# GRU solved by turns: the steps of h and of r*h made and multiplied in two halves of their rows

### What does this kernel compute?

```python
x = x + _L0_cond_ref(x, cond, ...)            # shared expert + 2 of 8 routed experts
# GRU, with video = cond, seq = x
xz = jnp.einsum('btd,de->bte', seq, W_z)      # xr, xh likewise with W_r, W
vz = video @ C_z + b_z                        # vr, vh likewise
def step(h, xs):
    xzt, xrt, xht = xs
    z = jax.nn.sigmoid(xzt + h @ U_z + vz)
    r = jax.nn.sigmoid(xrt + h @ U_r + vr)
    hh = jnp.tanh(xht + r * h @ U + vh)
    h_new = (1.0 - z) * h + z * hh
    return (h_new, h_new)
_, out_t = jax.lax.scan(step, h0, xs)         # 2048 steps, B = 2, E = 512
x = x + out
```

### Which lines change?

In turns 4 to 6 each step of h, and each step of r*h, is written by two VectorE instructions, for row blocks 0 and 1 and for row blocks 2 and 3, each of which counts up the semaphore. TensorE waits for the first half, multiplies the two row blocks of it into all four output blocks (8 matmuls), waits for the second half, and multiplies that (8 matmuls). The number of matmuls stays the same.

```diff
--- before.py
+++ after.py
@@ -41,6 +41,8 @@
 FINE = TURNS - 1 - EXACT
 RESETS = (1, 3, 4, 5)
 LOW = 2048.0
+HALVES = 2
+BY_HALF = (slice(0, KD // HALVES), slice(KD // HALVES, KD))
 R, Z, C = range(3)
 ROW = CH + 2
 CHECKS = FINE + 1
@@ -1381,10 +1383,10 @@
 
             @block.tensor
             def _(pe):
-                def add(to, weights, columns):
+                def add(to, weights, columns, rows=range(KD)):
 
                     for m in range(KD):
-                        for k in range(KD):
+                        for k in rows:
                             ins = nc.tensor.matmul(to[:, m, :], weights[:, k, m * P:(m + 1) * P], columns[:, k, :],
                                                    start=False, stop=m == KD - 1 and k == KD - 1,
                                                    skip_group_check=True)
@@ -1424,8 +1426,6 @@
                                 pe.wait_ge(guess_loaded[b], 2 * 16 * (c + 1))
                             elif k <= EXACT:
                                 pe.wait_ge(rh_done[b], c * EXACT + k)
-                            else:
-                                pe.wait_ge(rh_step_done[b], c * FINE + k - EXACT)
                             step = guess_rh[b][:] if k == 0 else rh16[b][:] if k <= EXACT else rh_step(b, k)
                         elif k == 0:
                             pe.wait_ge(guess_loaded[b], 2 * 16 * (c + 1))
@@ -1433,9 +1433,14 @@
                         elif k <= EXACT:
                             pe.wait_ge(h_done[b], n)
                             step = before(h16[b])
-                        else:
-                            pe.wait_ge(h_step_done[b], c * FINE + k - EXACT)
-                            step = h_step(b, k)
+                        if k > EXACT:
+
+                            made, step = (rh_step_done, rh_step(b, k)) if gate == C else (h_step_done, h_step(b, k))
+                            pe.wait_ge(made[b], HALVES * (c * FINE + k - EXACT - 1) + 1)
+                            add(bank[b][gate], g.u_hi[:, gate], step, range(KD // HALVES))
+                            pe.wait_ge(made[b], HALVES * (c * FINE + k - EXACT))
+                            add(bank[b][gate], g.u_hi[:, gate], step, range(KD // HALVES, KD)).then_inc(done[b], 1)
+                            return
                         add(bank[b][gate], g.u_hi[:, gate], step).then_inc(done[b], 1)
 
                     def low(b, gate, turns):
@@ -1530,7 +1535,7 @@
 
                 def square_steps(c, k):
                     for b in streams:
-                        act.wait_ge(rh_step_done[b], c * FINE + k - EXACT)
+                        act.wait_ge(rh_step_done[b], HALVES * (c * FINE + k - EXACT))
                     nc.scalar.activation(square[:, k - EXACT - 1], steps[:, k - EXACT - 1], ACT.Square,
                                          accum_out=g.left[:, k - EXACT - 1, bass.ds(c, 1)]).then_inc(squared, 1)
 
@@ -1665,13 +1670,15 @@
                             nc.vector.tensor_tensor(product(b, k)[:], r[b][:], before(state(b, k - 1)), ALU.mult
                                                     ).then_inc(rh_made[b], 1)
                             dve.wait_ge(rh_made[b], c * (FINE - 1) + k - EXACT)
-                            nc.vector.tensor_tensor(rh_step(b, k), product(b, k)[:],
-                                                    rh16[b][:] if k == EXACT + 1 else product(b, k - 1)[:],
-                                                    ALU.subtract).then_inc(rh_step_done[b], 1)
+                            for rows in BY_HALF:
+                                nc.vector.tensor_tensor(rh_step(b, k)[:, rows], product(b, k)[:, rows],
+                                                        (rh16 if k == EXACT + 1 else products[(k - 1 - EXACT) % 2])[b][:, rows],
+                                                        ALU.subtract).then_inc(rh_step_done[b], 1)
                         else:
-                            dve.wait_ge(h_step_done[b], c * FINE + k - EXACT)
-                            nc.vector.tensor_tensor(rh_step(b, k), r[b][:], h_step(b, k), ALU.mult
-                                                    ).then_inc(rh_step_done[b], 1)
+                            for half, rows in enumerate(BY_HALF):
+                                dve.wait_ge(h_step_done[b], HALVES * (c * FINE + k - EXACT - 1) + half + 1)
+                                nc.vector.tensor_tensor(rh_step(b, k)[:, rows], r[b][:, rows], h_step(b, k)[:, rows], ALU.mult
+                                                        ).then_inc(rh_step_done[b], 1)
 
                     if k in RESETS:
                         for b in streams:
@@ -1706,9 +1713,10 @@
                                                           ).then_inc(begun[b], 1)
                             else:
                                 free(k + 1)
-                                nc.vector.tensor_tensor(h_step(b, k + 1), before(state(b, k)),
-                                                        before(h16[b] if k == EXACT else state(b, k - 1)), ALU.subtract
-                                                        ).then_inc(h_step_done[b], 1)
+                                for rows in BY_HALF:
+                                    nc.vector.tensor_tensor(h_step(b, k + 1)[:, rows], before(state(b, k))[:, rows],
+                                                            before(h16[b] if k == EXACT else state(b, k - 1))[:, rows],
+                                                            ALU.subtract).then_inc(h_step_done[b], 1)
                         if k + 1 < TURNS and k + 1 not in RESETS:
                             reset_states(b, k + 1)
 
```

### What did one profiled run look like?

The page is one execution under the profiler, slowest core; times in us unless marked ns, Lnnn a source line. Parts: engine busy times, 40 slices in busy tenths (PEclk is TensorE's granted clock), DMA queues, the critical chain, the costliest instruction groups (busy, mean ns, idle before and its releaser), DMA issues. The chain is left out here.

```text
span 2068.6 us, 41662 instructions
## 1 busy us (share of the span) xinstructions
PE 1873.7 (91%) x16645; PEld 1590.8 (77%) x16645; DVE 1229.2 (59%) x2034; ACT 963.4 (47%) x1639; POOL 189.7 (9%) x243
## 2 busy tenths in 40 slices
PE   6899999999998999968998988888888888888886
PEld 5688888888877888836776767888888888888785
DVE  5562333323336555544555546888888888888887
ACT  5410111101115555532354245777777777777776
POOL 0037400000000111141221100000000000000000
PEclk9999999999999999989999999999999999999999
DMA  7487611011125444446675643111111111111112
GB/s 275 186 323 260 237 41 41 5 36 41 41 65 190 153 152 153 136 172 237 217 246 185 210 166 103 63 61 61 61 61 61 61 61 61 61 61 61 61 61 71
DMA packets 144135, 248.08 MB, mean 120 GB/s; under 512 B 43110, under 2 KB 80486, under 8 KB 138171
## 3 DMA queue, kind: packets, MB, share of 16 engines
q1 hardware_dynamic: 125578, 186.46, 26.8%
q0 software_dynamic: 18480, 60.57, 8.2%
HBM read 131.91 MB, written 115.08 MB: 119 GB/s over the span
## 5 line engine op out<-in xcount | busy, mean ns | idle before, releaser
L1388 PE MATMUL gate_b<-steps,u_hi 128*128 128x128 f16 x4096 | 254.8, 219 | 76.5 <-DVE steps L1709 72.3
L1388 PEld LDWEIGHTS gate_b<-steps,u_hi 128*128 128x128 f16 x4096 | 230.4, 98 | 96.5 <-DVE steps L1709 85.6
L1633 DVE TENSOR_TENSOR_SCAN h_b<-keep_b,gain_b 128x520 f32<-128x520 f32 (+1 forms) x224 | 278.1, 1242 | 15.5 <-DVE gain_b L1690 3.0
L621 DVE TENSOR_TENSOR work<-work,sh_factor 128x512 f32<-128x512 f32 x64 | 44.0, 688 | 347.1 <-PE sh_factor L417 327.1
L468 ACT ACTIVATE work<-sh_up 128x512 f32<-128x512 f32 x64 | 38.3, 598 | 445.1 <-PE sh_up L417 445.1
L1388 PE MATMUL gate_b<-h_b,u_hi 128*128 128x128 f16 x2560 | 166.5, 219 | 13.9 <-DVE h_b L1633 11.0
L1388 PEld LDWEIGHTS gate_b<-h_b,u_hi 128*128 128x128 f16 x2560 | 147.2, 97 | 35.8 <-DVE h_b L1633 32.8
L1085 PE MATMUL in_bank<-in_x_lo,w_hi 128*128 128x512 f32 x384 | 152.9, 398 | 0.0
L1129 ACT ACTIVATE shares_kept<-in_bank,gate_bias 128x512 f32<-128x512 f32 x48 | 32.9, 685 | 189.7 <-PE in_bank L1086 175.7
L922 DVE TENSOR_TENSOR hidden_parts<-rt_x_turn,hidden_parts 128x512 fp32r<-128x512 f32 x71 | 49.1, 692 | 102.1 <-ACT hidden_parts L879 102.1
L1551 ACT ACTIVATE x_cols<-gate_b 128x512 f32<-128x512 f32 x128 | 76.5, 597 | 68.6 <-PE gate_b L1388 68.6
(11 more groups left out here) (257 smaller groups left out, 4367.1 us busy)
## 6 DMA issues: line engine op xcount, KB each, us to landing
share_in_b<-input_shares SPq DMA_DIRECT2D x34, 768.0 KB, 6.9
input_shares<-shares_kept SPq DMA_DIRECT2D x24, 1024.0 KB, 4.5
x_sorted<-work SPq DMA_DIRECT2D x1, 18432.0 KB, 48.0
x_cols<-x_sorted SPq DMA_DIRECT2D x71, 256.0 KB, 2.6
routed_rows<-x_cols POOLq DMA_DIRECT2D x71, 256.0 KB, 2.4
work<-in_x_dram SPq DMA_DIRECT2D x8, 1024.0 KB, 5.8
work<-in_x_dram POOLq DMA_DIRECT2D x32, 256.0 KB, 3.1
shared_t<-x_cols SPq DMA_DIRECT2D x8, 1024.0 KB, 5.3
```

Source lines behind the costliest of these rows:

```text
L621: nc.vector.tensor_tensor(hidden[j % 2], bent[j % 2], factor[j % 2][:], ALU.mult).then_inc(hid_step, 1)
L1388: ins = nc.tensor.matmul(to[:, m, :], weights[:, k, m * P:(m + 1) * P], columns[:, k, :], start=False, stop=m == KD - 1 and k == KD - 1, s ...
L1633: return nc.vector.tensor_tensor_scan(flat(to), flat(keep), flat(gain), 0.0, ALU.mult, ALU.add)
```

### How fast was the old version?

| what | before |
|---|---|
| median of 3 runs (lowest to highest) | 2073.39 us (2072.81 to 2074.5) |
| the profiled execution's own time; its span | 2070.41 us; 2068.6 us |
| granted TensorE clock, mean | 0.979 |
| busy: TensorE matmul (PE) | 1873.7 us, 91% of the span |
| busy: VectorE (DVE) | 1229.2 us, 59% |
| busy: ScalarE (ACT) | 963.4 us, 47% |
| busy: GpSimd (POOL) | 189.7 us, 9% |

### What happened to the run time?

The edit saved 0.51% of the run time.

The changed kernel took 2063.1 us (median of 5 runs, 2062.62 to 2065.4) beside 2072.94 us for the kernel before: ratio 0.9949, 95% interval 0.9938 to 0.9959. It is 9.8 us faster. The profiled execution took 2062.91 us over a span of 2061.2 us, at a mean granted clock of 0.978.

The account below looks back on a forecast made before the run. Where the change acts, VectorE and TensorE were taken to alternate, TensorE idle 72.3 us for steps of h. Turns of -0.27, -0.12 and -0.25 us sum to -0.64 us, times 16: -10 us, mostly kept: 2064 us, range 2058 to 2071.

Parts of the forecast that it names:

- The first half is there 0.26 to 0.27 us sooner and the second comes in time.: Steps in each chunk's last three turns: eight matmuls of a half need about 0.5 us, whole product ends 0.27 us sooner.
- A split instruction costs VectorE 0.08 us.: VectorE, 12 added instructions a chunk: a full step occupies it about 0.60 us, a half about 0.34 us; +0.08 us per split.
- Turn 4 -0.27, turn 5 -0.12, turn 6 -0.25 us.: Path through each chunk's last three turns: changes per turn from TensorE's shorter waits less split costs, -0.64 us a chunk.
- Extra waits inside a group of matmuls may cost TensorE something.: TensorE's matmul groups, split by a second wait: an unsized reason to keep only most of the -10 us.
- sum of -10 us: Whole kernel: -0.64 us a chunk, times 16 chunks, of which the forecast kept most.
- The account of turn 5: Second stream's reset gate waits for its step: -0.27, less 0.08 for the earlier split step and 0.07 for a split product: -0.12 us.
- The strongest way to slower: VectorE sets the pace throughout: 12 instructions at 0.08 us over 16 chunks add 15 us, about 2089 us; slower 0.08.

### Why was the prediction right, and what it left out?

The forecast was 2064 us, 0.45% faster; the kernel took 2063.1 us, ratio 0.9949 (0.9938 to 0.9959).

The main cause of the gain: in turns 4 to 6 TensorE starts on the first half of a step of h 0.28 us sooner (0.48 us after VectorE begins the step, before 0.76 us), on that of a step of r*h 0.27 us sooner (0.48 instead of 0.75 us, in turn 5), and the chain from there to the next chunk is 0.64 us shorter, 49.88 instead of 50.52 us a chunk, 16 times. With the same halves, but with TensorE waiting for both of them, a chunk took 50.88 us and the kernel became 0.31% slower than the one before (0.19 to 0.43%). So the earlier start brings 1.00 us a chunk, and making halves costs 0.36 us of it.

Point by point:

- "The first half is there 0.26 to 0.27 us sooner and the second comes in time." A half took 0.42 us instead of 0.69 us, and TensorE's start moved by 0.28 us. The Trainium skill, VectorE: DVE Perf Modes, in the section The TRN2 errata, gives (N+151)/0.96 ns for a float32 tensor_tensor add of N elements, checked there at 512 and 2048; an estimate by it for 256 is 424 ns. The trace agrees, with 422 ns.
- "A split instruction costs VectorE 0.08 us." Measured 0.06 to 0.07 us: what follows starts 0.67 us after a pair, where it started about 0.61 us after a whole step. The two halves overlap: two of 0.42 us end 0.76 us after the first began. The Trainium skill, VectorE: DVE Perf Modes, in the same section, says that many small tiles pay the latency exposed between instructions once per tile; if the 151 cycles of its formula are taken for that price, an estimate is 157 ns for a split. The trace shows less than half of that here.
- "Turn 4 -0.27, turn 5 -0.12, turn 6 -0.25 us." Measured -0.27, -0.13 and -0.25 us. In turn 6 the product follows the step at 0.67 us instead of 0.73 us, since its first half needs only the step's first half, as forecast.
- "Extra waits inside a group of matmuls may cost TensorE something." This step missed. 16, 32 and 48 matmuls took 1.07, 1.96 and 2.84 to 2.85 us with the wait in the middle, and 1.07, 1.96 and 2.84 to 2.95 us before. The forecast kept back about 0.6 us of its sum of -10 us for this.
- The account of turn 5 spoke of the second stream's reset gate alone, and of the product's halves as a cost of 0.07 us. It left out a second path to the end of the turn, through the first stream's product and candidate, which comes as late. With h in halves and the product whole, that path decides: the candidate's matmuls waited 0.60 us for the product, turn 5 took 0.13 us more than before instead of 0.13 us less, and a chunk took 50.20 us. So half of the gain, 0.32 of 0.64 us a chunk, depends on the product's halves, and 0.26 us of that on those of turn 5: with product halves in turn 5 alone turns 4 and 5 took the same time as with the whole change. That the forecast of -0.12 us for turn 5 came out is in part luck, since the path that it left out was shortened just as much: in the changed kernel the candidate is there at 1638.16 us, and VectorE begins the next gain at 1638.19 us.
- Product halves alone do not pay. With h whole and the products in halves, the kernel took 2082.68 us beside 2073.56 us, in part since TensorE's clock fell in most chunks; where it stayed full, a chunk took 50.63 to 50.69 us, about 0.14 us more than before. Alone the two kinds of halves give -0.32 and +0.14 us, together -0.64 us: 0.46 us better than their sum. Of this 0.33 us lies in turn 5 (+0.13 and +0.07 us alone, -0.13 us together), where the two paths end together (before, the candidate was there at 1640.22 us and VectorE free for it at 1640.26 us) and only shortening both shortens the turn. The rest lies in turn 6 (-0.19 and +0.07 us alone, -0.25 us together), where the first half of the product can follow the first half of the step only if both are in halves.
- The strongest way to slower, 15 us if VectorE set the pace throughout, did not come about. Even with TensorE waiting for both halves, so with no earlier start, the 12 instructions cost 0.36 us a chunk, about 6 us in all: 0.21 us in turn 5, but 0.06 us in turn 4, where VectorE still had 0.89 us of idle time behind the products, and 0.09 us in turn 6, where the product follows the step at 0.68 instead of 0.73 us.

### What carries over to other kernels?

Where a waiting engine can begin on part of its input, price the split by the start-to-start time of the producer's instructions, not by their durations: two halves that did not wait for each other cost 0.06 to 0.07 us more than the whole here. Then look for the other path that ends at the same join, here the candidate's beside the reset gate's; splitting one of two paths of nearly equal length can lose more than it brings, as here in turn 5, which took 0.13 us longer with halves of h alone. In an experiment that undoes one part, keep the semaphore updates in the same form, or the experiment measures those too.

### What did the runs show of the hardware that I had not expected?

With a semaphore update by two instead of one, VectorE's instruction started 0.06 to 0.07 us later (0.79 instead of 0.72 us after the instruction it waits for); with h halves alone that was 50.35 against 50.20 us a chunk. In the built program two things differ: the update has another form, and the wait becomes an instruction of its own. Which of them costs the time was not tried. The Trainium skill, Trainium Kernel Development and Optimization, under Key Constraints, says that compute semaphores must increment by 1; on VectorE the increment by two worked here, at that price, and the measurement decides.

TensorE's granted clock stayed at 1.00 in the 14 full chunks read from the kernel before, the changed one and the other runs, but not in the two runs with product halves alone (with the whole step of h counting its semaphore up by two, and by one). There TensorE had waited 1.96 to 2.03 us ahead of turn 6 (1.63 us in the kernel before), and after that wait the clock fell to 0.50 (1.2 GHz) in part of many chunks; with updates by one such a chunk took up to 52.57 us, and the first one 54.38 us, where one at full clock took 50.66 us. The wait alone does not decide it: with updates by one it was 1.96 us in the four chunks that kept full clock as well, and with updates by two it was 2.03 us in seven chunks at full clock and in the seven after them at a mean clock of 0.97. What else the fall hangs on stays open.
